# State-space step of a language-model tower: newest convolution tap on VectorE, halo inside the columns, skip through GpSimd, paired delta products, and the stage's schedule laid out anew

## The chip, the cores and the metric

One core of one Trainium2 chip runs the whole program in one launch. The metric is device time in microseconds, median of three runs. The core's engines each run their own instruction stream: TensorE (PE, with its weight loads shown as PEld), VectorE (DVE), ScalarE (ACT), GpSimd (POOL) and SyncE (SP), which issues the transfers here. Streams meet only at semaphores: an instruction that increments one, and a `wait_ge` in front of another.

## The reference, cut to what matters

The program embeds 4096 tokens (2 batches of 2048, 256 features), applies attention, then a bidirectional state-space layer (Mamba), then a feed-forward net. The change is in the state-space layer alone:

```python
xz = x @ in_w.T
xh, z = jnp.split(xz, 2, axis=-1)                    # 512 channels each
xp = jnp.pad(xh, ((0, 0), (D_CONV - 1, 0), (0, 0)))
xc = conv_b + sum((xp[:, k:k + L, :] * conv_w[:, k] for k in range(D_CONV)))   # 4 taps
xc = jax.nn.silu(xc)
proj = xc @ xproj_w.T                                # dt (16), Bm (16), Cm (16)
delta = jax.nn.softplus(dt @ dt_w.T + dt_b)
deltaA = jnp.exp(jnp.einsum('bld,dn->bldn', delta, A))
deltaBu = jnp.einsum('bld,bln->bldn', delta * xc, Bm)
# scan over time, 16 states: h = dA * h + dBu ; y = sum over n of h * c
y = ys.transpose(1, 0, 2) + xc * D_param             # the skip
y = y * jax.nn.silu(z)
return y @ out_w.T
```

It runs once forward and once on the flipped sequence, with other weights.

## The kernel before, in words

The stages stand one after the other: embedding and q/k/v, attention, its output with a layer norm, the state-space stage (function `mamba`, the only one whose body the change touches beyond a weight layout), and the output projection with the feed-forward net.

**Steps and slots.** `mamba` has STEPS = 16 steps: 2 directions, 2 batches, 4 chunks of CH = 512 time columns. A step has 64 *slots*, one per state n (16) and channel group i (4 groups of 128 channels). The main loop of each engine runs over the slots; slot k of step s is tile t = 64 s + k. The products of one slot are:

- ScalarE, `turn` (L1233): one quarter tb = i of the scaled copy `bu` for state n + 1, that is du transposed times the column of B. `bu` has NBU = 3 buffers, so this copy waits until state n − 2 has been injected whole. Then the exponential `da` (L1248), NDA = 5 buffers.
- TensorE, `inject` (L1118): four 128x128 transposes bring a group of `bu` into one of NX = 2 PSUM banks `ps_x`.
- VectorE: the scan (L1322) of 512 columns over `da` and `ps_x` into `hs` (8 buffers); on every fourth slot a small reduce (L1327) keeps the last column as `carry`, except in the last chunk of a sequence.
- GpSimd: `g = hs * cb` (L1047), NG = 4 buffers.
- TensorE, `add` (L1130), LAG = 4 slots later: four transposes that accumulate g into `ps_y`, one bank for each group, over the 16 states.

**Fills.** Between inject and add, TensorE makes the inputs of step s + 1 in pieces. Each piece is one *fill* of one of NA = 2 shared PSUM banks `ps_a`, and a fill waits (`evacuated`) until the fill two before it has been taken out. In the order of the data: XH (input projection, 2 matmuls per group, L1065), CONV (4 tap matmuls with diagonal weights `taps`, L1082, and three short ones over the 3 columns of `halo` from the chunk before, L1087), PROJ (4 matmuls, L1092), BT (16-row transposes, L1096), DELTA (one 16-row matmul per group, L1100), Z (gate projection, 2 matmuls per quarter, L1068) and DUT (transposes of `du`, L1106). YT (L1074) transposes the gated result of the step before the present one for storing. The skip xc * D is four matmuls per group with a diagonal `skips` into `ps_y` (L1136).

**What sets the order.** Three tables written by hand, PE_AT, ACT_AT and DVE_AT, say behind which slot an engine does which piece. ScalarE takes XH (L1173), YT (L1177), PROJ (L1181), Z (L1185) and DUT (L1187) out of PSUM; at SILU it applies Silu to all of `xc` (L1192) and to `zs` (L1197), with a table load before and after; at SOFTPLUS it does exp and log of two groups of `delta` (L1203, L1205). VectorE takes the convolutions (`take_conv`, L1263), caps delta (`cap`, L1272), joins it (`join`, L1279) and gates the finished step in slots 2 to 5 (`gate`, L1296). GpSimd makes `du` (`make_du`, L1034) after slot 44. Before the first slot, a prologue loads the weights, builds `taps` (L1303) and `skips` (L1306) on VectorE, and makes the inputs of step 0. Step 15 has no fills beside it.

Of the kernel before, what the change touches and what calls it, by code (L numbers as in the profile page):

```python
# [857 lines left out]
def mamba(nc, sem, dirs, win_scr, xp_scr, dtw_scr, xn_scr, y_scr, c_scr):  # L858

    with ExitStack() as ctx:  # L860
# [78 lines left out]
        parts = {j: KD if j < CONV or Z <= j < DUT else DC if j < YT else ND if j == PROJ else 1 for j in sequence}
        PE_FROM = {0: XH, 2: XH + 1, 4: XH + 2, 6: XH + 3,  # L940
                   8: CONV, 12: CONV + 1, 16: CONV + 2, 20: CONV + 3,
                   28: PROJ, 33: BT, 34: DELTA, 35: DELTA + 1, 40: DELTA + 2, 41: DELTA + 3,
                   44: YT, 45: YT + 1, 46: YT + 2, 47: YT + 3, 48: Z,
                   50: DUT, 51: DUT + 1, 52: DUT + 2, 53: DUT + 3, 54: Z + 1, 56: Z + 2, 58: Z + 3}
        PE_AT = {k + part: (j, part) for k, j in PE_FROM.items() for part in range(parts[j])}
        SKIP_AT = 5
        SILU, SOFTPLUS = FILLS, FILLS + 1
        ACT_AT = {5: XH, 7: XH + 1, 9: XH + 2, 11: XH + 3,
                  27: SILU, 35: PROJ, 37: BT, 39: SOFTPLUS, 45: SOFTPLUS + 1,
                  48: YT, 49: YT + 1, 50: YT + 2, 51: YT + 3, 53: Z,  # L950
                  54: DUT, 55: DUT + 1, 56: DUT + 2, 57: DUT + 3, 59: Z + 1, 61: Z + 2, 63: Z + 3}
        JOIN = FILLS
        DVE_AT = {11: CONV, 15: CONV + 1, 19: CONV + 2, 23: CONV + 3,
                  34: DELTA, 35: DELTA + 1, 37: JOIN, 38: JOIN + 1,
                  40: DELTA + 2, 41: DELTA + 3, 43: JOIN + 2, 44: JOIN + 3}
        DU_AT = 44
        GATE_AT = 2
# [632 lines left out]
```

## Time and profile before

| | us |
|---|---|
| runs shown | 3945.74, 3943.44, 3937.96 (median 3943.44) |
| profiled execution, its own time | 3942.12 |
| its span in the trace | 3940.3 |
| PE busy | 3642.9 (92% of the span) |
| DVE busy | 2970.8 (75%) |
| ACT busy | 2765.8 (70%) |
| POOL busy | 1451.6 (37%) |
| the state-space stage, from first scaled copies to last gate | about 1882 to 3613 |

The mean TensorE clock granted over the span was 0.963 of full speed. The busy share is an average over stages of different kinds, so the stage is read by itself: first one whole step against another, then one step in stretches that follow the tables, then the rows of one engine inside a stretch, where the distance between starts tells what an instruction costs in a full stream. In the trace's rows, several instructions of one kind in a row stand on one line with their count, and the duration is that from the first start to the last end.

### The profile page before, as it was taken

What the parts mean: (1) busy time and instruction counts of PE and PEld (TensorE: products, weight loads), DVE (VectorE), ACT (ScalarE), POOL (GpSimd) and SP (SyncE); (2) the same over time, 40 slices, a digit from 0 to 9 for tenths busy, and PEclk for the clock granted to TensorE, in tenths of its full rate; (3) what the DMA queues carried; (4) which work ended last, traced back from release to release, by engine and by line L of the source; (5) the groups of instructions that cost most, each with busy time, mean ns of one, the idle gap of its engine ahead of it and who ended that gap; (6) DMA issues with size and microseconds to landing.
All of it is one profiled execution on the core that took longest, in us unless ns stands there. A gap on an engine that the chain in (4) does not pass through costs nothing. (4 is left out here: it accounts for less than half of the span.)

```text
span 3940.3 us, 64166 instructions
## 1 busy us (share of the span) xinstructions
PE 3642.9 (92%) x20577; PEld 1970.5 (50%) x20577; DVE 2970.8 (75%) x3944; ACT 2765.8 (70%) x3830; POOL 1451.6 (37%) x1284
## 2 busy tenths in 40 slices
PE   7699999999999999945899999999999999996999
PEld 4223333233323333222677767777777777775554
DVE  5799999899989999333778888888888888886111
ACT  2246666666666666812888999999888989996232
POOL 3000000000000000000677877777777877786000
PEclk9789999999999999977999999999999999998999
DMA  5510101010100100042011111111111111113221
GB/s 136 150 42 4 41 4 41 4 42 16 30 22 23 38 7 4 5 138 81 33 44 55 60 55 55 59 63 53 52 47 54 60 55 55 49 55 102 81 92 49
DMA packets 121702, 202.32 MB, mean 51 GB/s; under 512 B 25392, under 2 KB 68368, under 8 KB 121456
## 3 DMA queue, kind: packets, MB, share of 16 engines
q1 hardware_dynamic: 101264, 173.97, 13.7%
q10 hardware_dynamic: 18656, 20.85, 1.7%
q0 software_dynamic: 1536, 4.20, 0.7%
q8 instruction: 158, 2.59, 0.3%
q14 instruction: 88, 0.72, 0.1%
HBM read 147.83 MB, written 50.72 MB: 50 GB/s over the span
## 5 line engine op out<-in xcount | busy, mean ns | idle before, releaser
L1047 POOL TENSOR_TENSOR m_g<-m_hs,m_cb 128x512 f32<-128x512 f32 x1024 | 1295.4, 1280 | 379.3 <-DVE m_hs L1322 376.3
L661 DVE TENSOR_REDUCE a_mx<-a_ps_m 128x1 f32<-128x512 f32 x2048 | 1311.8, 686 | 156.4 <-PE a_ps_m L520 139.2
L632 ACT ACTIVATE a_probs<-a_ps_s 128x1024 f32<-128x1024 f32 x1024 | 995.0, 1020 | 466.5 <-PE a_ps_s L557 465.9
L1322 DVE TENSOR_TENSOR_SCAN m_hs<-m_da,m_carry,m_ps_x 128x512 f32<-128x512 f32 x768 | 967.8, 1274 | 177.8 <-PE m_ps_x L1118 157.1
L1248 ACT ACTIVATE m_da<-m_delta,m_a_cur 128x512 f32<-128x512 f32 x1024 | 734.0, 717 | 102.1 <-DVE m_hs L1322 101.2
L520 PE MATMUL a_ps_m<-a_k,a_q 112*128 112x512 bf16 x2048 | 732.0, 394 | 41.9 <-DMA a_q<-q_scr 26.5
L1233 ACT ACTIVATE m_bu<-m_dut,m_bt 128x512 f32<-128x512 f32 x1024 | 730.8, 714 | 0.2
L1118 PEld LDWEIGHTS m_ps_x<-m_ident,m_bu 128*128 128x128 f32 x4096 | 494.6, 144 | 383.4 <-issue 302.0
L1118 PE MATMUL m_ps_x<-m_ident,m_bu 128*128 128x128 f32 x4096 | 635.0, 278 | 41.8 <-DVE m_hs L1322 28.8
L1130 PE MATMUL m_ps_y<-m_ident,m_g 128*128 128x128 f32 x4096 | 625.5, 276 | 14.0 <-POOL m_g L1047 14.0
L557 PE MATMUL a_ps_s<-a_q,a_k 115*128 115x512 bf16 (+1 forms) x2048 | 611.3, 381 | 1.4
L534 PE MATMUL a_ps_o<-a_probs,a_v 128*32 128x512 f32 x4096 | 546.4, 605 | 0.7 <-ACT a_probs L632 0.7
L520 PEld LDWEIGHTS a_ps_m<-a_k,a_q 112*128 112x128 bf16 (+1 forms) x2048 | 200.0, 98 | 670.9 <-DVE a_mx L661 271.0
L480 POOL CAST a_neg_parts<-a_neg 128x16 bf16<-128x16 f32 x32 | 6.3, 196 | 1411.8 <-DVE a_neg L664 1411.8
L1130 PEld LDWEIGHTS m_ps_y<-m_ident,m_g 128*128 128x128 f32 x4096 | 487.4, 143 | 18.8 <-POOL m_g L1047 18.3
L1322 DVE TENSOR_TENSOR_SCAN m_hs<-m_da,m_ps_x 128x512 f32<-128x512 f32 x256 | 309.7, 1216 | 99.4 <-PE m_ps_x L1118 73.9
L557 PEld LDWEIGHTS a_ps_s<-a_q,a_k 115*128 115x128 bf16 x2048 | 195.3, 98 | 216.4 <-ACT a_probs L632 39.3
L1082 PE MATMUL m_ps_a<-m_xh,m_taps 128*128 128x512 f32 (+3 forms) x512 | 260.2, 595 | 2.4 <-ACT m_xh L1173 2.4
L534 PEld LDWEIGHTS a_ps_o<-a_probs,a_v 128*32 128x32 f32 x4096 | 80.7, 108 | 207.3 <-issue 197.8
L1065 PE MATMUL m_ps_a<-m_xn,m_win 128*128 128x512 f32 x256 | 133.7, 609 | 24.1 <-DVE m_skips L1306 23.6
L1068 PE MATMUL m_ps_a<-m_win,m_xn 128*128 128x512 f32 x256 | 135.8, 617 | 6.6 <-DVE m_delta L1279 3.8
L1489 ACT ACTIVATE ffn_hid<-ffn_ps_g,ffn_b 128x512 f32<-128x512 f32 x64 | 43.2, 686 | 134.2 <-PE ffn_ps_g L1451 134.1
(154 smaller groups left out, 2461.4 us busy)
## 6 DMA issues: line engine op xcount, KB each, us to landing
m_cb<-c_scr SPq DMA_DIRECT2D x128, 512.0 KB, 3.7
y_scr<-m_ysb SPq DMA_DIRECT2D x16, 1024.0 KB, 6.7
ffn_y<-y_scr SPq DMA_DIRECT2D x16, 1024.0 KB, 10.2
a_k<-k_scr SPq DMA_DIRECT2D x224, 64.0 KB, 2.2
a_q<-q_scr SPq DMA_DIRECT2D x224, 64.0 KB, 2.6
m_xn<-xn_scr SPq DMA_DIRECT2D x16, 512.0 KB, 5.1
q_scr<-p_partsq SPq DMA_DIRECT2D x24, 256.0 KB, 2.4
k_scr<-p_partsk SPq DMA_DIRECT2D x24, 256.0 KB, 2.6
```

The source lines that it names most:

```text
L520: nc.tensor.matmul(bank(i), q_st[0:KQ, buf, bass.ds(c, 1), h, st * P:(st + 1) * P].rearrange("p c n -> p (c n)"), k_st[0:KQ, buf, h, tc * ...
L534: last = nc.tensor.matmul(ps_o[h * VW:(h + 1) * VW, :], v_st[:, buf, t, h], probs[:, t % 2, h], start=t == 0, stop=t == NT - 1)
L557: last = nc.tensor.matmul(ps_s[half][:, i], k_st[0:KQM, buf, 2 * half + i, t * P:(t + 1) * P], q_st[0:KQM, buf, bass.ds(c, 1), 2 * half + ...
L632: nc.scalar.activation(probs[:, t % 2, 2 * half:2 * half + 2], ps_s[half][:, :, :], ACT.Exp, scale=float(DK) ** -0.5).then_inc(exped, 1)
L661: nc.vector.reduce_max(mx[:, i // NC, i % NC:i % NC + 1], bank(i), AX.X).then_inc(m_maxed, 1)
L1047: nc.gpsimd.tensor_tensor(g[:, t % NG], hs[:, t % NHS], cb[:, quarter % 2, n % CQ], ALU.mult).then_inc(g_ok, 1)
L1082: last = nc.tensor.matmul(bank[:, here], taps[:, z, dt, DC - 1 - back], xh[:, dt, there], start=first, stop=final and p == 0)
L1118: last = nc.tensor.transpose(ps_x[:, t % NX, tb * P:(tb + 1) * P], bu[:, (s * DS + n) % NBU, tb, i * P:(i + 1) * P], ident[:, :])
L1130: last = nc.tensor.matmul(ps_y[:, i, tb * P:(tb + 1) * P], g[:, t % NG, tb * P:(tb + 1) * P], ident[:, :], is_transpose=True, start=n == 0 ...
L1233: nc.scalar.activation(bu[:, m % NBU, tb], dut[:, s % 2, tb], ACT.Copy, scale=bt[:, s % 2, tb, n:n + 1]).then_inc(bt_ok, 1)
L1248: nc.scalar.activation(da[:, t % NDA], delta[:, q, i], ACT.Exp, scale=a_cur[:, z, i, n:n + 1]).then_inc(da_ok, 1)
L1322: nc.vector.tensor_tensor_scan(hs[:, t % NHS, rev], da[:, t % NDA, rev], ps_x[:, t % NX, rev], carry[:, n, i:i + 1] if p else 0.0, ALU.mul ...
```

## The change

The diff, cut to its core:

```diff
-NDA, NHS, NG, NBU = 5, 8, 4, 3
+NDA, NHS, NG, NBU = 7, 8, 5, 3
+HB = DC - 1
...
-        xh = sb("xh", [P, ND, CH], FP32)
-        halo = sb("halo", [P, ND, DC - 1], FP32)
+        xh = sb("xh", [P, ND, HB + CH + HB], FP32)
+        skip = sb("skip", [P, CH], FP32)
...
+        PE_AT = {XH: (-8, -7), XH + 1: (-6, -5), XH + 2: (-3, -2), XH + 3: (0, 1),
...
+        ACT_AT = {XH: -3, XH + 1: -1, XH + 2: 2, XH + 3: 5, SILU: 24, YT: 25, YT + 1: 26, YT + 2: 28, YT + 3: 29,
...
+        SKIP_AT = (2, 5, 8, 13)
...
+        def by_dve(m):
+
+            return m % 2 == 1
...
-                    sp.dma_start(wdt[:, z], dtw_scr[z]).then_inc(w_in, 16)
+                    for first in (X_DT, X_DT2):
+                        sp.dma_start(wdt[first:first + R, z], dtw_scr[z]).then_inc(w_in, 16)
...
+                    if n == SKIP_AT[i]:
+                        if s or i:
+                            pool.wait_ge(skipped, s * ND + i)
+                        nc.gpsimd.tensor_scalar(skip[:, :], xc[:, s % 2, i], cols[:, where(s)[0], 2, i:i + 1], None, ALU.mult).then_inc(skip_ok, 1)
...
-                        for tap in range(DC - 1 if p and final else 0):
...
+                        back = part + 1
+                        start = HB + back if z else HB - back
+                        last = nc.tensor.matmul(bank, taps[:, z, dt, DC - 1 - back], xh[:, dt, start:start + CH], start=first, stop=final)
...
-                        last = nc.tensor.matmul(bank, wdt[:, z, dt * P:(dt + 1) * P], proj[X_DT:X_DT + R, q], start=True, stop=True)
+                        rows = slice(X_DT2, X_DT2 + R) if dt % 2 else slice(X_DT, X_DT + R)
+                        last = nc.tensor.matmul(bank, wdt[rows, z, dt * P:(dt + 1) * P], proj[rows, q], start=True, stop=True)
...
-                    if n == SKIP_AT:
+                    if n == SKIP_AT[i] + 1:
+                        pe.wait_ge(skip_ok, s * ND + i + 1)
                         for tb in range(NTB):
-                            nc.tensor.matmul(ps_y[:, i, tb * P:(tb + 1) * P], xc[:, s % 2, i, tb * P:(tb + 1) * P], skips[:, where(s)[0], i],
-                                             start=False, stop=False)
...
+                            last = nc.tensor.matmul(ps_y[:, i, tb * P:(tb + 1) * P], skip[:, tb * P:(tb + 1) * P], ident[:, :],
+                                                    is_transpose=True, start=False, stop=False)
...
-                    nc.scalar.activation(xc[:, s % 2], xc[:, s % 2], ACT.Silu).then_inc(x_ok, 1)
+                    for dt in range(ND):
+                        last = nc.scalar.activation(xc[:, s % 2, dt], xc[:, s % 2, dt], ACT.Silu, bias=cols[:, where(s)[0], 0, dt:dt + 1])
...
+                    if by_dve(m) and tb == NTB - 1:
+                        return
...
-                    nc.vector.tensor_scalar(xc[:, q, j - CONV], ps_a[:, f % NA], cols[:, z, 0, j - CONV:j - CONV + 1], None, ALU.add
+                    nc.vector.scalar_tensor_tensor(out=xc[:, q, dt], in0=xh[:, dt, HB:HB + CH], scalar=conv_w[:, z, dt, DC - 1:DC],
+                                                   in1=ps_a[:, f % NA], op0=ALU.mult, op1=ALU.add).then_inc(conved, 1)
...
+                    nc.vector.tensor_scalar(bu[:, m % NBU, NTB - 1], dut[:, s % 2, NTB - 1], bt[:, s % 2, NTB - 1, n:n + 1], None, ALU.mult
+                                            ).then_inc(bt_dve, 1)
```

In words:

- The newest tap leaves TensorE: `take_conv` multiplies and adds it in the operation that empties the bank. The bias goes into Silu, which becomes four calls, one a group. The three old columns stand in the same row as the new ones (`xh`, 518 wide), so the short halo matmuls go, and a CONV fill has 3 matmuls.
- The skip is multiplied by GpSimd, one operation of 512 columns a group, and TensorE adds it by four transposes.
- The weights of DELTA stand on two groups of rows (0 to 15 and 96 to 111); two DELTA fills follow one another behind slots 35 and 40. PROJ has 112 output rows instead of 80.
- Of the 64 scaled copies of a step VectorE makes 8 (quarter 3 of every odd state), behind slot 1 of the state before.
- `da` has 7 buffers, `g` 5. The input weights are loaded in two halves with a semaphore each, and the prologue waits for 16 loads instead of 14.
- All three tables are new. On TensorE, XH moves to slots 56 to 62 of the step before that and slots 0 and 1, CONV ends at slot 18 (was 23), YT stands at slots 20, 21, 24, 25 (was 44 to 47), PROJ at 26 to 29, the first Z at 30, 31, BT at 32, the other Z at 46 to 51 and DUT at 52 to 55. On ScalarE, SILU stands at 24 (was 27) and the YT takes at 25, 26, 28, 29 (were 48 to 51).

How the instructions stand now is shown at three places, in rows of the order of the built program.

TensorE, before, slots 23 and 24: the last CONV fill with its halo, then the first slot with a skip (L1118 is inject, L1130 add):

```order
L1082 MATMUL m_ps_a<-m_xh,m_taps 128x509
L1087 MATMUL m_ps_a<-m_halo,m_taps 128x3
L1087 MATMUL m_ps_a<-m_halo,m_taps 128x2
L1087 MATMUL m_ps_a<-m_halo,m_taps 128x1
L1118 MATMUL m_ps_x<-m_ident,m_bu 128x128 x4
L1130 MATMUL m_ps_y<-m_ident,m_g 128x128 x4
L1136 MATMUL m_ps_y<-m_skips,m_xc 128x128 x4
```

TensorE, changed, from the YT fill of slot 24 to the first PROJ matmul of slot 26 (L1148 is inject, L1160 add, L1108 YT, L1120 PROJ):

```order
L1108 MATMUL m_ps_a<-m_ident,m_zs 128x128 x4
L1148 MATMUL m_ps_x<-m_ident,m_bu 128x128 x4
L1160 MATMUL m_ps_y<-m_ident,m_g 128x128 x4
L1108 MATMUL m_ps_a<-m_ident,m_zs 128x128 x4
L1148 MATMUL m_ps_x<-m_ident,m_bu 128x128 x4
L1160 MATMUL m_ps_y<-m_ident,m_g 128x128 x4
L1120 MATMUL m_ps_a<-m_xc,m_wxp 112x512
```

Where convolution and skips stood, two YT fills now stand between the last convolution and PROJ, and each of them needs a bank that ScalarE has emptied of the YT fill two before.

ScalarE, before, from the exponential of slot 27 to that of slot 28 (L1192 and L1197 are the Silu calls, L1213 the second table load):

```order
L1248 ACTIVATE m_da<-m_delta,m_a_cur 128x512
L1192 ACT_TABLE_LOAD
L1192 ACTIVATE m_xc<-m_xc 128x2048
L1197 ACTIVATE m_zs<-m_zs 128x2048
L1213 ACT_TABLE_LOAD
L1233 ACTIVATE m_bu<-m_dut,m_bt 128x512
L1248 ACTIVATE m_da<-m_delta,m_a_cur 128x512
```

ScalarE, changed, from the exponential of slot 24 to the second YT take behind slot 26 (L1276 is the scaled copy, L1291 the exponential, L1214 the YT take):

```order
L1291 ACTIVATE m_da<-m_delta,m_a_cur 128x512
L1230 ACT_TABLE_LOAD
L1230 ACTIVATE m_xc<-m_xc,m_cols 128x512 x4
L1236 ACTIVATE m_zs<-m_zs 128x2048
L1252 ACT_TABLE_LOAD
L1276 ACTIVATE m_bu<-m_dut,m_bt 128x512
L1291 ACTIVATE m_da<-m_delta,m_a_cur 128x512
L1214 ACTIVATE m_ysb<-m_ps_a 128x512
L1276 ACTIVATE m_bu<-m_dut,m_bt 128x512
L1291 ACTIVATE m_da<-m_delta,m_a_cur 128x512
L1214 ACTIVATE m_ysb<-m_ps_a 128x512
```

The Silu block stands three slots earlier than it did, and the first two YT takes now stand right behind it.

VectorE, before, slots 2 to 6 (L1322 is the scan, L1296 the gate, L1327 the reduce):

```order
L1296 TENSOR_TENSOR m_zs<-m_ps_y,m_zs 128x4x128
L1322 SCALAR_TENSOR_TENSOR m_hs<-m_da,m_carry,m_ps_x 128x512
L1327 TENSOR_REDUCE m_carry<-m_hs 128x4
L1296 TENSOR_TENSOR m_zs<-m_ps_y,m_zs 128x4x128
L1322 SCALAR_TENSOR_TENSOR m_hs<-m_da,m_carry,m_ps_x 128x512
L1296 TENSOR_TENSOR m_zs<-m_ps_y,m_zs 128x4x128
L1322 SCALAR_TENSOR_TENSOR m_hs<-m_da,m_carry,m_ps_x 128x512
L1296 TENSOR_TENSOR m_zs<-m_ps_y,m_zs 128x4x128
L1322 SCALAR_TENSOR_TENSOR m_hs<-m_da,m_carry,m_ps_x 128x512 x2
```

VectorE, changed, slots 1 to 6 (L1373 is the scan, L1355 the scaled copy, L1340 the gate, L1378 the reduce, L1307 the convolution take):

```order
L1355 TENSOR_SCALAR m_bu<-m_dut,m_bt 128x512
L1373 SCALAR_TENSOR_TENSOR m_hs<-m_da,m_carry,m_ps_x 128x512
L1340 TENSOR_TENSOR m_zs<-m_ps_y,m_zs 128x4x128
L1373 SCALAR_TENSOR_TENSOR m_hs<-m_da,m_carry,m_ps_x 128x512
L1378 TENSOR_REDUCE m_carry<-m_hs 128x4
L1340 TENSOR_TENSOR m_zs<-m_ps_y,m_zs 128x4x128
L1373 SCALAR_TENSOR_TENSOR m_hs<-m_da,m_carry,m_ps_x 128x512
L1340 TENSOR_TENSOR m_zs<-m_ps_y,m_zs 128x4x128
L1373 SCALAR_TENSOR_TENSOR m_hs<-m_da,m_carry,m_ps_x 128x512
L1340 TENSOR_TENSOR m_zs<-m_ps_y,m_zs 128x4x128
L1373 SCALAR_TENSOR_TENSOR m_hs<-m_da,m_carry,m_ps_x 128x512
L1307 SCALAR_TENSOR_TENSOR m_xc<-m_xh,m_conv_w,m_ps_a 128x512
```

Beside the four gates VectorE now has a scaled copy and the first convolution take in these slots.

## Rows read from the trace of the kernel before

**Rows 1.** Windows, steps 0 and 1: us; busy of PE, PEld, DVE, ACT, POOL; PEclk; DMA share, GB/s:

```profile
1882.00:1995.30 113.30, 105.25 (x657) 78.93 (x656) 86.98 (x92) 100.86 (x157) 84.53 (x67) 0.96 0.10 34
1995.30:2107.80 112.50, 107.73 (x685) 81.15 (x684) 93.32 (x97) 99.73 (x157) 86.11 (x69) 0.97 0.16 53
```

**Rows 2.** Windows, step 5: slots 0–7, 8–19, 20–23, 24–31, 32–45, 46–63:

```profile
2434.80:2448.30 13.50, 13.50 (x80) 9.39 (x78) 12.59 (x15) 12.46 (x23) 10.77 (x10) 1.00 0.24 80
2448.30:2471.10 22.80, 22.80 (x141) 16.54 (x139) 17.76 (x19) 17.53 (x27) 15.96 (x13) 1.00 0.14 47
2471.10:2478.70 7.60, 7.60 (x49) 5.55 (x47) 5.99 (x8) 4.90 (x7) 5.15 (x5) 1.00 0.01 2
2478.70:2492.60 13.90, 13.90 (x106) 11.63 (x105) 10.53 (x12) 13.81 (x18) 9.50 (x9) 1.00 0.10 38
2492.60:2516.00 23.40, 19.73 (x134) 14.35 (x133) 22.58 (x25) 22.32 (x36) 17.90 (x15) 1.00 0.14 48
2516.00:2544.60 28.60, 27.11 (x188) 21.32 (x187) 23.39 (x23) 28.60 (x51) 26.72 (x22) 1.00 0.22 74
```

**Rows 3.** Timeline of PE, step 5, slots 23 to 25 (start, us, then the instruction):

```profile
2476.36 1.02 PE L1082 MATMUL m_ps_a<-m_xh,m_taps 128*128 128x509 f32 x2
2477.21 0.72 PE L1087 MATMUL m_ps_a<-m_halo,m_taps 128*128 128x3 f32 x6
2477.80 0.63 PE L1118 MATMUL m_ps_x<-m_ident,m_bu 128*128 128x128 f32 x4
2478.27 0.60 PE L1130 MATMUL m_ps_y<-m_ident,m_g 128*128 128x128 f32 x4
2478.71 1.06 PE L1136 MATMUL m_ps_y<-m_skips,m_xc 128*128 128x128 f32 x8
2479.60 0.60 PE L1118 MATMUL m_ps_x<-m_ident,m_bu 128*128 128x128 f32 x4
```

**Rows 4.** Timeline of DVE, step 5:

```profile
2507.12 0.73 DVE L1272 TENSOR_SCALAR m_delta<-m_ps_a,m_cols 128x512 f32<-128x512 f32 x1
2507.76 1.27 DVE L1322 TENSOR_TENSOR_SCAN m_hs<-m_da,m_carry,m_ps_x 128x512 f32<-128x512 f32 x1
...
2539.61 4.79 DVE L1322 TENSOR_TENSOR_SCAN m_hs<-m_da,m_carry,m_ps_x 128x512 f32<-128x512 f32 x4 [0.26 <-PE m_ps_x L1118]
...
2544.62 2.54 DVE L1322 TENSOR_TENSOR_SCAN m_hs<-m_da,m_carry,m_ps_x 128x512 f32<-128x512 f32 x2
```

**Rows 5.** Timeline of DVE in the prologue, the building of taps:

```profile
1812.48 3.22 DVE L1303 TENSOR_SCALAR m_taps<-m_ident,m_conv_w 128x128 f32<-128x128 f32 x16 [21.39 <-DMA m_wdt<-dtw_scr]
```

**Rows 6.** Timeline of ACT, before step 0 and in step 5:

```profile
1878.13 3.16 ACT L1233 ACTIVATE m_bu<-m_dut,m_bt 128x512 f32<-128x512 f32 x5
...
2447.70 0.60 ACT L1173 ACTIVATE m_xh<-m_ps_a 128x512 f32<-128x512 f32 x1 [0.43 <-PE m_ps_a L1065]
2448.19 0.71 ACT L1233 ACTIVATE m_bu<-m_dut,m_bt 128x512 f32<-128x512 f32 x1
...
2476.55 1.28 ACT L1192 ACT_TABLE_LOAD   x1
2478.76 1.91 ACT L1192 ACTIVATE m_xc<-m_xc 128x2048 f32<-128x2048 f32 x1 [0.93 <-DVE m_xc L1263]
2480.58 1.89 ACT L1197 ACTIVATE m_zs<-m_zs 128x2048 f32<-128x2048 f32 x1
```

**Rows 7.** Timeline of POOL, step 5, from the making of du:

```profile
2515.46 4.98 POOL L1034 TENSOR_TENSOR m_du<-m_delta,m_xc 128x512 f32<-128x512 f32 x4
2520.41 12.41 POOL L1047 TENSOR_TENSOR m_g<-m_hs,m_cb 128x512 f32<-128x512 f32 x10
```

**Rows 8.** Timeline of PE, step 1, from the transposes of B to the second DELTA pair:

```profile
2054.87 0.39 PE L1096 MATMUL m_ps_a<-m_ident,m_proj 16*128 16x16 f32 x4 [0.60 <-ACT m_proj L1181]
...
2058.93 2.07 PE L1100 MATMUL m_ps_a<-m_proj,m_wdt 16*128 16x512 f32 x2
```

**Rows 9.** Windows, step 1, ahead of the second of these rows:

```profile
2057.50:2058.90 1.40, 1.40 (x8) 1.10 (x6) 1.31 (x2) 1.40 (x3) 1.18 (x1) 0.52 0.00 0
```

More of the change, by code:

```diff
@@ L34 @@
 ND = DI // P
-X_DT, X_B, X_C = 0, 32, 64
-XPW = X_C + DS
+X_DT, X_B, X_C, X_DT2 = 0, 32, 64, 96
+XPW = X_DT2 + R
 FF, RK = 1024, 64
@@ L927, in mamba, with due, scaled_by_act @@
         takes = {x: f + 1 for f, x in enumerate(by_act)}
+        def due(at, slot):
+            found = [(u, j) for j, k in at.items() for u in range(STEPS + 2) if (u - 1) * TILES + k == slot]
+            return sorted(found, key=lambda x: x[1])
+        def by_dve(m):
+            return m % 2 == 1
+        def scaled_by_act(m):
+            return (m + 1) * NTB - (m + 1) // 2
         def evacuated(eng, f):
@@ L937, in evacuated @@
                 eng.wait_ge(taken, takes[u, j])
[L939 to L957, printed above, removed]
         with nc.Block() as block:
@@ L1077, in fill @@
                         if dt == 0 and first:
[L1078 removed]
+                            pe.wait_ge(taps_ok, z + 1)
                             pe.wait_ge(taken, takes[s, XH + ND - 1])
[L1080 to L1088 removed]
+                        back = part + 1
+                        start = HB + back if z else HB - back
+                        last = nc.tensor.matmul(bank, taps[:, z, dt, DC - 1 - back], xh[:, dt, start:start + CH], start=first, stop=final)
                     elif j == PROJ:
@@ L1151, in _ @@
                         add(t - LAG)
-                    if t < LAST and k in PE_AT and (s + 1, PE_AT[k][0]) in number:
-                        fill(s + 1, *PE_AT[k])
+                    if t < LAST:
+                        for part in range(DC):
+                            for u, j in due({j: k[part] for j, k in PE_AT.items() if part < len(k)}, t):
+                                if (u, j) in number:
+                                    fill(u, j, part)
                 for j in range(YT, PROJ):
@@ L1223, in _ @@
                 nc.scalar.activation(a_cur[:, :], a_cur[:, :], ACT.Copy, scale=-1.0).then_inc(a_ok, 1)
-                for k in sorted(ACT_AT):
-                    stage_a(0, ACT_AT[k])
+                for slot in range(-2 * TILES, 0):
+                    for u, j in due(ACT_AT, slot):
+                        stage_a(u, j)
                 def turn(m, tb):
@@ L1329, in _ @@
                         gate(s - 1, k - GATE_AT)
-                    if s + 1 < STEPS and k in DVE_AT:
-                        stage_a(s + 1, DVE_AT[k])
+                    for u, j in due(DVE_AT, t):
+                        if u < STEPS:
+                            stage_a(u, j)
+                    if i == 1 and by_dve(s * DS + n + 1) and s * DS + n + 1 < STEPS * DS:
+                        turn(s * DS + n + 1)
                 for i in range(ND):
```

125 lines of the change are left out of this document (76 added, 49 removed).

## The prediction

> **What bounds the kernel now.** I read the stage by steps, then one step by stretches, then the rows inside a stretch. The sum is made against the profiled execution, 3942.1 us; the median of the runs is 3943.4, so the two are used as one. Runs shown differ by 7.8 us, 0.2% of the time: what is smaller than that counts here as no change.
>
> Sixteen steps of about 110 us make the state-space stage; the first takes 113.3 [rows 1]. In step 5 the six stretches add up to 109.8 us, and no engine bounds all of them [rows 2]: TensorE is busy for every microsecond of slots 0 to 31 (13.50, 22.80, 7.60, 13.90), VectorE has 22.58 of 23.40 in slots 32 to 45, and ScalarE 28.60 of 28.60 in slots 46 to 63, with GpSimd at 26.72. So each stretch is costed by itself, by the engine that ends last there.
>
> The prices are distances between starts in a full stream, or long rows divided by their counts.
> - TensorE: four transposes .44 (inject to add, 2477.80 is followed by 2478.27 and 2478.71), so a slot without a fill .88; a part of a fill 0.86 (2476.36 to 2477.21); a halo group .59 (2477.21 to 2477.80); a skip .89 (2478.71 to 2479.60) [rows 3].
> - VectorE: a scan (4.79 − 1.27)/3 = 1.17; four scans with their reduce 5.01, so .33 for the reduce; an operation that reads PSUM .64 (2507.12 to 2507.76) [rows 4].
> - ScalarE: a scaled copy (3.16 − .71)/4 = .61 [rows 6], an exponential the same, since both are 512 columns; a take .49 (2447.70 to 2448.19); table load 1.28; Silu of 2048 columns 1.82 for xc, 1.89 for z [rows 6].
> - GpSimd: a product g (12.41 − 1.28)/9 = 1.24; du 4.98 [rows 7].
>
> **The change, stretch by stretch.**
>
> *Prices that no row shows.* A Silu of 512 columns: at least a quarter of 1.82, at most the .71 that a copy lasts; I take .61, as for the copy of the same size, so four calls cost 2.45. A scaled copy on VectorE: 16 products of 128 columns took 3.22, .20 each [rows 5], and that is the lower bound for 512; the PSUM operation's .64 is the upper; I take .46, since 512 columns from SBUF lie nearer to the second row in size but have the faster source. The skip by GpSimd: .6 (half a g, as it reads one operand) to 1.24; four cost 2.4 to 5.0 a step, beside 84.5 to 86 busy of 110 [rows 1], so they lie under other work. The convolution take with a second operand: .64, like the other operations from PSUM. DELTA in pairs: two matmuls wholly side by side, or as now; TensorE has 3.7 us idle in that stretch [rows 2], so it is worth nothing, at worst .3 a step.
>
> *Slots 0 to 7: 13.5 → 13.9.* TensorE loses six of its eight XH parts and gets three tap matmuls, 11.3; VectorE ends last: eight scans 9.4, two reduces .66, four gates and the convolution that is moved here 5 × .64, one copy .46, together 13.7, and .2 for the meeting of two engines.
>
> *Slots 8 to 19: 22.8 → 18.7.* TensorE: 12 × .88 + 9 tap matmuls × .86 + one skip .44 = 18.7 (before: 12 tap matmuls, three halo groups, no skip: 22.6). VectorE comes to 17.9 (12 scans, three reduces, three convolutions, two copies) and becomes nearly as late.
>
> *Slots 20 to 23: 7.6 → 5.0.* The last convolution is gone; two transposed fills come. VectorE: 4 × 1.17 + .33 = 5.0; TensorE 4.4.
>
> *Slots 24 to 31: 13.9 → 18.5.* TensorE's own work: 8 × .88, YT .88, PROJ four and Z two parts × .86, a skip .44: 13.5, as before. But the third YT fill, at slot 24, needs the bank of the first, and that is taken on ScalarE behind the whole Silu block. The block cannot start early: ScalarE's copy at slot 24 rewrites a `bu` buffer whose last reader is the injection of slot 19. From there: copy .61, exponential .61, table 1.28, four Silu 2.45, Silu of z 1.9, table 1.3, copy and exponential 1.2, take .5 to .6: 10.0 us. TensorE gets from that injection to the fill in about 6.3, and waits 3.7. Then YT at slot 25 waits .3 for its take, and PROJ, which needs the third YT's bank (taken behind slot 28 on ScalarE), 1.0. Stalls of 5.0 in all. VectorE stalls with it: scan 25 needs an exponential that stands behind the block. The block used to end beside skip matmuls (24 to 27) that waited for nothing of it.
>
> *Slots 32 to 45: 23.4 → 23.8.* VectorE: 14 × 1.17 + 3 × .33 + 8 × .64 + 2 × .46 = 23.4, .9 more than its 22.58 now; half of its present .8 idle stays, as the softplus chain between caps and joins is the same.
>
> *Slots 46 to 63: 28.6 → 29.3.* ScalarE gets lighter: four YT takes go, two go out of 36 copies and exponentials, two XH takes come. TensorE gets the six parts of XH: 18 × .88 + 12 × .86 + 5 × .44 = 28.4. GpSimd makes du (4.98) first and 18 g (22.3), with one skip, 27.9 to 28.5; its lag behind du leaves TensorE a wait at slot 49. I add .9, between nothing and TensorE's whole idle time of 1.5 now.
>
> The sum is 109.2 against 109.8: −.6 a step, −8 over 14 steps. **Step 0** has no gates and no YT in either version, so the stall at 24 is less, and its clock was .96: I take −10, between −4 (the present step's 113.3 coming down to 109) and −13. **The prologue**: eight of 32 taps and the eight skip diagonals go (16 × .20 = −3.2), the taps wait for two loads more and Silu costs .6 more; Z's weights no longer hold XH up: +1, with ±3 kept. Step 15 has no fills and stays. On SP's queue the first half of the second direction's weights is put ahead of loads of C in step 6, but waits only for XH parts that are then filled; the earlier YT frees the store of y, which stood in front of the next load of C. Both are hidden: the queue moved 81 GB/s at most in step 5 [rows 2]. **Forecast: 3942 − 8 − 10 + 1 = 3925 us**, by itself 3905 to 3945.
>
> **The rivals.**
>
> *A. The stall at slot 24 is hidden.* If ScalarE got to its Silu block earlier than the injection of slot 19, or if the scans behind ran on, slots 24 to 31 would take 13.5. For it: `da` has seven buffers now. Against it: the copy's wait is not touched by that. −5.0 × 14: 3855 us. Chance .12.
>
> *B (slower). The stall lets TensorE's clock fall.* In step 1 TensorE waited .60 us for a take, then ran transposes of 16 rows [rows 8]; the granted clock then stood at .52, the lower of its two levels, 1.2 instead of 2.4 GHz [rows 9], a DELTA row took 2.07 there [rows 8], and that step took 112.5 us against 109.8 [rows 1, 2], 2.7 more. The changed kernel puts a wait of about 3.7 us in front of slots where TensorE is the bound, in every step, behind six slots with transposes alone. If two slots with a fill then run at double time, that is 2 × 1.74 = 3.5 a step: 3925 + 49 = 3974 us. It decides from 1.25 us a step upwards (17 us over 14 steps): below that the kernel is still no slower than now. Against it: step 5 has 3.7 us of idle TensorE in slots 32 to 45 at a granted clock of 1.00 [rows 2]. Chance .22.
>
> *C. VectorE's copies collide with GpSimd.* The copies are the first operations in these slots in which VectorE reads and writes SBUF alone, in float32 with one scalar, beside GpSimd's g of 1.24 us [rows 7], which runs 26.72 of 28.60 us in slots 46 to 63 [rows 2]. If each of the four or five copies in stretches bound by VectorE waits for a running g, up to 1.24 each, that is 4 to 5 us a step: about 3990. In the trace scans beside g keep their 1.17 with no gap [rows 4, 7], but a scan reads PSUM as its second operand, so it does not settle it. Chance .07. The Trainium skill's page "SBUF — State Buffer", section "Who interferes with whom", says just this: such a one-input VectorE operation may take the port pair that it shares with GpSimd for its whole instruction, and whoever comes second waits. By that rule the forecast would move to C's time when GpSimd is first, or GpSimd alone would lose eight times .46 when VectorE is first, which is hidden. No run shown so far has such a pair side by side in this stage.
>
> *D. The change does less than it says.* If the halo columns or the skip's semaphore bound the convolution or the adds, the 4 us of slots 8 to 19 shrink. The halo copy is three columns wide and ScalarE has 5 us to spare there (17.53 of 22.80) [rows 2]; a microsecond a step lost so would give 3925 + 14 = 3939, inside the forecast's range and its chance.
>
> **How the numbers follow.** Forecast .59, A .12, B .22, C .07. The range leaves out A's full size and C, 19 in 100: from 3880 (half of A beyond the lower end of the forecast's own range, less what step 0 may give) to 3980 (B with two slow fills and half a microsecond a step of error in the prices). Faster by over 0.2% (below 3934): A and three quarters of the forecast, .57. Within 0.2%: the upper quarter of the forecast and the mildest part of B, .17. Slower: the rest of B, and C, .26.
>
> **What would show it.** Right: in the changed profile a steady step of about 109; slots 8 to 19 near 18.7; TensorE idle of 3 to 4 us in front of a YT fill at slot 24, released by ScalarE's take L1214, and a second wait in front of PROJ; a VectorE copy L1355 of .46; slots 46 to 63 bound by TensorE with an idle time released by GpSimd. Wrong: no wait at slot 24 (A); a granted clock near .5 in slots 24 to 31 of most steps (B); copies L1355 of over 1 us (C); slots 46 to 63 below 28 or above 31.

## The result and the profile after

The changed kernel takes 3934.67 us (median of 16 runs, 3928.61 to 3941.03) against 3945.32 of the kernel before (16 runs): ratio 0.9978, interval 0.9971 to 0.9985, a gain of 10.7 us by the medians (0.27%), 0.22% by the ratio. The forecast was 3925, 17 us below the profiled execution. The sign was right, the mechanism mostly, the size not: between half (8.3 us, by the profiled executions) and not quite two thirds (by the medians) of the gain came. The profiled execution takes 3933.78 us, its span is 3931.4, 8.9 shorter than before.

First the page's busy times of the changed kernel, then its windows as in [rows 2]: step 5 in the same six stretches, step 15 up to the last gate, and step 0:

```profile
PE 3530.5 (90%) x19905; PEld 1886.6 (48%) x19905; DVE 3017.5 (77%) x4056; ACT 2686.5 (68%) x3762; POOL 1554.6 (40%) x1349
```

```profile
2423.40:2437.40 14.00, 13.09 (x79) 8.79 (x79) 13.50 (x17) 12.01 (x20) 10.34 (x9) 1.00 0.25 77
2437.40:2456.30 18.90, 18.90 (x125) 14.26 (x124) 18.17 (x21) 13.54 (x22) 17.24 (x14) 1.00 0.16 56
2456.30:2461.30 5.00, 4.15 (x33) 3.28 (x31) 4.95 (x6) 4.97 (x7) 4.43 (x4) 1.00 0.01 2
2461.30:2479.50 18.20, 15.20 (x88) 11.73 (x88) 10.94 (x12) 16.68 (x28) 12.24 (x11) 0.91 0.10 30
2479.50:2503.60 24.10, 18.81 (x132) 13.95 (x130) 23.84 (x28) 20.99 (x33) 19.25 (x16) 1.00 0.13 46
2503.60:2533.10 29.50, 27.94 (x188) 21.78 (x188) 24.45 (x27) 26.35 (x46) 28.92 (x24) 1.00 0.23 72
3515.50:3609.50 94.00, 74.35 (x552) 60.34 (x551) 89.91 (x80) 73.65 (x115) 88.89 (x70) 0.98 0.15 51
1881.80:1987.70 105.90, 94.34 (x607) 70.08 (x606) 89.91 (x100) 96.35 (x154) 91.05 (x72) 0.98 0.11 36
```

The six stretches were forecast at 13.9, 18.7, 5.0, 18.5, 23.8 and 29.3; they are 14.0, 18.9, 5.0, 18.2, 24.1 and 29.5. TensorE has lost 112 us of busy time over the whole kernel and the step, by these windows, only 0.1: what slots 8 to 23 gain (6.5 us) slots 24 to 31 give back (4.3), and the rest goes in small pieces.

The wait behind slots 24 to 31 stands where the forecast put it. ScalarE from the copy of slot 24 to the first YT take, with the third take, then TensorE (start, us, instruction):

```profile
2454.10 0.72 ACT L1276 ACTIVATE m_bu<-m_dut,m_bt 128x512 f32<-128x512 f32 x1 [1.50 <-PE m_ps_x L1148]
2454.73 0.71 ACT L1291 ACTIVATE m_da<-m_delta,m_a_cur 128x512 f32<-128x512 f32 x1
2455.46 1.28 ACT L1230 ACT_TABLE_LOAD   x1
2456.75 2.57 ACT L1230 ACTIVATE m_xc<-m_xc,m_cols 128x512 f32<-128x512 f32 x4
2459.22 1.90 ACT L1236 ACTIVATE m_zs<-m_zs 128x2048 f32<-128x2048 f32 x1
2461.14 1.28 ACT L1252 ACT_TABLE_LOAD   x1
...
2463.67 0.57 ACT L1214 ACTIVATE m_ysb<-m_ps_a 128x512 f32<-128x512 f32 x1
...
2467.69 0.58 ACT L1214 ACTIVATE m_ysb<-m_ps_a 128x512 f32<-128x512 f32 x1
```

```profile
2464.30 0.66 PE L1108 MATMUL m_ps_a<-m_ident,m_zs 128*128 128x128 f32 x4 [3.30 <-ACT m_ysb L1214]
...
2466.02 1.10 PE L1108 MATMUL m_ps_a<-m_ident,m_zs 128*128 128x128 f32 x4
...
2468.62 1.06 PE L1120 MATMUL m_ps_a<-m_xc,m_wxp 128*112 128x512 f32 x2
```

ScalarE's copy waits for an injection (1.50 us, the one of slot 19), and from its start to the end of the take are 10.1 us (forecast 10.0). TensorE waits 3.30 for that take (forecast 3.7). Then the same transposes last 1.10 instead of .66. Three windows of the changed kernel show the clock granted in the wait and behind it.

```profile
2461.30:2464.30 3.00, 0.00 (x1) 0.00 (x1) 1.15 (x1) 2.99 (x5) 3.00 (x4) 1.00 0.00 0
2464.30:2465.30 1.00, 1.00 (x9) 1.00 (x10) 0.00 (x0) 1.00 (x2) 1.00 (x1) 0.99 0.15 61
2465.30:2468.60 3.30, 3.30 (x17) 3.12 (x16) 2.14 (x3) 3.30 (x7) 1.41 (x2) 0.50 0.46 140
```

TensorE does nothing for 3 us, starts again at the upper level (0.99), and a microsecond later is granted .50, the lower level of 1.2 GHz, for 3.3 us. That is rival B's event. Its price was small here: it fell on transposes before PROJ, which by the forecast was to wait 1.3 us more anyway. PROJ began 14.5 us after the copy's start; the bank that it needs was free with the end of the third YT take at 2468.27, so the slow transposes held it up by at most .35 us.

**Where the 8 us are missing.** By the distances of first scans and the last gate, in the two traces (the last gate of the kernel before ends at 3617.2, where the stage's end was put at about 3613):

| piece | before | after | forecast | measured |
|---|---|---|---|---|
| up to the first scan | 1882.0 | 1881.8 | +1 | −.2 |
| step 0 | 113.3 | 105.9 | −10 | −7.4 |
| steps 1 to 14 | 1533.0 | 1527.8 | −8 | −5.2 |
| step 15 | 88.9 | 94.0 | 0 | +5.1 |
| what follows | 323.1 | 321.9 | 0 | −1.2 |

By these pieces the kernel gained 8.9 us where 17 were forecast: step 15, step 0 and steps 1 to 14 fell short by 5.1, 2.6 and 2.8, and the first and the last piece gave back 1.2 each.

The largest miss is the last step. The windows of step 15 before, and GpSimd's and VectorE's rows of its beginning after:

```profile
3528.30:3617.20 88.90, 75.04 (x568) 62.54 (x568) 81.18 (x72) 78.08 (x123) 80.91 (x66) 0.98 0.16 54
```

```profile
3511.43 8.71 POOL L1074 TENSOR_TENSOR m_g<-m_hs,m_cb 128x512 f32<-128x512 f32 x7
3521.76 1.28 POOL L1074 TENSOR_TENSOR m_g<-m_hs,m_cb 128x512 f32<-128x512 f32 x1 [1.62 <-DVE m_hs L1373]
...
3532.57 1.73 POOL L1079 TENSOR_SCALAR m_skip<-m_xc,m_cols 128x512 f32<-128x512 f32 x1
3534.27 16.28 POOL L1074 TENSOR_TENSOR m_g<-m_hs,m_cb 128x512 f32<-128x512 f32 x13
```

```profile
3517.81 2.62 DVE L1355 TENSOR_SCALAR m_bu<-m_dut,m_bt 128x512 f32<-128x512 f32 x1
```

Without fills, TensorE and ScalarE have room in step 15 (busy 74.35 and 73.65 of 94.00 us). GpSimd and VectorE had 8 us to spare in the kernel before, busy 80.91 and 81.18 of 88.90: 64 products at 1.24 us alone make 79. Now GpSimd has four skip products more and VectorE eight copies, and they are busy 88.89 and 89.91. They also hold each other up: the copy that starts under the run of seven g lasts 2.62 us instead of .46, and GpSimd then waits 1.62 for the scan behind it.

### The profile page after: what moved, and what is told of

Its sections match the earlier page's. It is cut to its first block and busy times, and to the rows that moved or that the text cites. A ratio compares the mean times of both kernels' runs of the same rounds, so it can differ in the third digit from the quotient of the medians.

```text
span 3931.4 us, 63129 instructions
## 1 busy us (share of the span) xinstructions
PE 3530.5 (90%) x19905; PEld 1886.6 (48%) x19905; DVE 3017.5 (77%) x4056; ACT 2686.5 (68%) x3762; POOL 1554.6 (40%) x1349
## 3 DMA queue, kind: packets, MB, share of 16 engines
q1 hardware_dynamic: 101328, 174.16, 13.9%
## 5 line engine op out<-in xcount | busy, mean ns | idle before, releaser
L1373 DVE TENSOR_TENSOR_SCAN m_hs<-m_da,m_carry,m_ps_x 128x512 f32<-128x512 f32 x768 | 960.3, 1270 | 152.7 <-PE m_ps_x L1148 123.8
L1148 PE MATMUL m_ps_x<-m_ident,m_bu 128*128 128x128 f32 x4096 | 636.5, 279 | 100.8 <-DVE m_hs L1373 84.5
L1291 ACT ACTIVATE m_da<-m_delta,m_a_cur 128x512 f32<-128x512 f32 x1024 | 720.8, 712 | 3.1 <-DVE m_hs L1373 3.1
L1276 ACT ACTIVATE m_bu<-m_dut,m_bt 128x512 f32<-128x512 f32 x896 | 638.5, 713 | 92.4 <-PE m_ps_x L1148 92.1
L1148 PEld LDWEIGHTS m_ps_x<-m_ident,m_bu 128*128 128x128 f32 x4096 | 483.8, 142 | 435.1 <-issue 331.4
L1160 PE MATMUL m_ps_y<-m_ident,m_g 128*128 128x128 f32 x4096 | 630.1, 277 | 28.5 <-POOL m_g L1074 27.2
L1160 PEld LDWEIGHTS m_ps_y<-m_ident,m_g 128*128 128x128 f32 x4096 | 485.9, 143 | 41.2 <-POOL m_g L1074 35.4
L1373 DVE TENSOR_TENSOR_SCAN m_hs<-m_da,m_ps_x 128x512 f32<-128x512 f32 x256 | 306.9, 1213 | 82.4 <-PE m_ps_x L1148 50.1
L1116 PE MATMUL m_ps_a<-m_xh,m_taps 128*128 128x512 f32 x384 | 195.8, 596 | 2.1 <-ACT m_xh L1210 2.1
L1475 PE MATMUL ffn_ps_h<-ffn_wo,ffn_y 128*128 128x256 f32 x512 | 115.2, 386 | 22.4 <-DMA ffn_h<-h_scr 22.4
```

Source lines behind the costliest of these rows:

```text
L1148: last = nc.tensor.transpose(ps_x[:, t % NX, tb * P:(tb + 1) * P], bu[:, (s * DS + n) % NBU, tb, i * P:(i + 1) * P], ident[:, :])
L1160: last = nc.tensor.matmul(ps_y[:, i, tb * P:(tb + 1) * P], g[:, t % NG, tb * P:(tb + 1) * P], ident[:, :], is_transpose=True, start=n == 0 ...
L1276: nc.scalar.activation(bu[:, m % NBU, tb], dut[:, s % 2, tb], ACT.Copy, scale=bt[:, s % 2, tb, n:n + 1]).then_inc(bt_ok, 1)
L1291: nc.scalar.activation(da[:, t % NDA], delta[:, q, i], ACT.Exp, scale=a_cur[:, z, i, n:n + 1]).then_inc(da_ok, 1)
L1373: nc.vector.tensor_tensor_scan(hs[:, t % NHS, rev], da[:, t % NDA, rev], ps_x[:, t % NX, rev], carry[:, n, i:i + 1] if p else 0.0, ALU.mul ...
L1475: last = nc.tensor.matmul(ps_h[:, t], y[:, buf, k, t * P:(t + 1) * P], wo[:, k], start=k == 0, stop=k == NY - 1)
```

## The experiments

Ten kernels, each compared with the kernel before on the same chip. All are edits of the changed kernel; ytfirst27nc, bt33 and bt33last build on ytfirst27. Stretches are means over the six steps like step 5 (2, 5, 6, 9, 10, 13); for the changed kernel they are 13.99, 18.59, 5.00, 18.42, 24.15, 29.46, together 109.62. On the chips of these runs the kernel before took 3940.8 to 3943.2 us in the median, against 3945.3 beside the changed kernel, so differences of under 5 us from the changed kernel's 3934.67 are read from the traces and not from the times.

**late24** and **late27**: YT back to its old place, and then the Silu block too (late27 has SILU: 27 in the last line). XH, CONV, PROJ, Z and their takes move with it; the edit is cut here.

```diff
...
-                 YT: (20,), YT + 1: (21,), YT + 2: (24,), YT + 3: (25,), PROJ: (26, 27, 28, 29),
...
+                 PROJ: (28, 29, 30, 31), BT: (33,), DELTA: (35,), DELTA + 1: (35,), DELTA + 2: (40,), DELTA + 3: (40,),
+                 YT: (44,), YT + 1: (45,), YT + 2: (46,), YT + 3: (47,), Z: (48, 49), Z + 1: (50, 51),
...
+        ACT_AT = {XH: 1, XH + 1: 3, XH + 2: 5, XH + 3: 7, SILU: 24,
...
```

> The YT fills are put back to slots 44 to 47, behind them all four Z and DUT, XH in the last four slots and the first four, CONV at 6 to 18, PROJ at 28 to 31; the Silu block of ScalarE stays behind slot 24. Theory (TensorE's wait in slots 24 to 26 is for the bank of the YT fill, whose take stands behind the Silu block): slots 24 to 31 fall from 18.5 to between 14 and 15.5 us, what is left being VectorE's wait for the exponential of slot 25; a step takes about 105.5 and the kernel about 3880 us. Rival (the Silu block alone starves the scans, the bank does not matter): slots 24 to 31 stay at 17 to 18.5 and the time within 10 us of the changed kernel's 3934.

> As late24, with the Silu block behind slot 27 instead of 24. Theory (at slot 27 ScalarE has made three more exponentials ahead of the block, since the copies of slots 24 to 27 all wait for the same injection, that of slot 19): VectorE's wait shrinks to about 1.4 us, slots 24 to 31 take 12 to 13 us, a step about 104, the kernel about 3860. Rival (the place of the block does not matter, only its length): the same as late24 within 6 us.

late24: slots 24 to 31 fall to 15.2, as the theory said, but the kernel takes 3931.7 us (ratio 0.9972, 0.9960 to 0.9983), as the changed kernel does, and not the 3880 expected. What was won is lost elsewhere: slots 8 to 19 take 20.0, 32 to 45 24.9, 46 to 63 30.8. The moved fills are the likely reason; how much each costs is not tested. late27: 12.7 there, and 3891.95 us (0.9875, 0.9858 to 0.9891); the total of 3860 was missed by the same three stretches. The rows of late27's step 5, slots 24 to 31 and 46 to 63:

```profile
2449.66:2462.34 12.68, 11.25 (x75) 8.45 (x76) 10.94 (x12) 12.65 (x18) 12.11 (x11) 1.00 0.12 41
2486.66:2517.50 30.84, 29.33 (x198) 22.77 (x197) 25.83 (x26) 27.24 (x49) 29.43 (x24) 1.00 0.23 70
```

Against 18.20 the step saves 5.5 in one stretch and loses 1.3 in the other; and TensorE's clock is 1.00 in slots 24 to 31, where there is no long wait. The rival of late27 falls: with YT away, the place of the block is worth 40 us (3931.7 to 3891.95).

**only27**: one entry of one table.

```diff
-        ACT_AT = {XH: -3, XH + 1: -1, XH + 2: 2, XH + 3: 5, SILU: 24, YT: 25, YT + 1: 26, YT + 2: 28, YT + 3: 29,
+        ACT_AT = {XH: -3, XH + 1: -1, XH + 2: 2, XH + 3: 5, YT: 25, YT + 1: 26, SILU: 27, YT + 2: 28, YT + 3: 29,
```

> The changed kernel with one entry of one table moved: ScalarE's Silu block behind slot 27 instead of 24, so that two of the four YT takes stand ahead of it and two behind. Theory (what ends last is the chain of banks through ScalarE's order: PROJ needs the bank of the third YT fill, whose take still stands behind the block): the wait moves from the YT fill of slot 24 to PROJ at slot 26 and ends at the same time, 14 us after the injection of slot 19; slots 24 to 31 stay between 17.5 and 19, the kernel within 10 us of 3934. Rival (the place of the Silu block alone decides, as between late24 and late27): 35 to 45 us faster than the changed kernel.

It took 3957.3 us (1.0035, 1.0023 to 1.0048), slower than the kernel before, where within 10 us of 3934 was expected. The place of the wait is the theory's, the size is not:

```profile
2475.91 2.05 PE L1120 MATMUL m_ps_a<-m_xc,m_wxp 128*112 128x512 f32 x2 [4.66 <-ACT m_ysb L1214]
```

```profile
2477.70:2481.10 3.40, 3.40 (x11) 2.25 (x10) 1.44 (x2) 3.40 (x6) 0.73 (x1) 0.50 0.00 0
```

PROJ waits 4.66 us for the take of the third YT, which still stands behind the block. But now the lower clock falls on PROJ, where TensorE is the bound: one part of PROJ (x2 in the row) lasts 2.05 instead of 1.06, the stretch 20.4 instead of 18.4. This is rival B at three fifths of its price (2.0 us a step instead of 3.5), and above the 1.25 us a step from which rival B reckoned the kernel to be slower than before. The rival (the block's place alone) falls.

**ytfirst27**, **bt33**: all takes of YT ahead of the block, which stands at 27 (bt33 has BT at 33 on TensorE and PROJ at 32 on ScalarE instead).

```diff
-                 YT: (20,), YT + 1: (21,), YT + 2: (24,), YT + 3: (25,), PROJ: (26, 27, 28, 29),
-                 Z: (30, 31), BT: (32,), DELTA: (35,), DELTA + 1: (35,), DELTA + 2: (40,), DELTA + 3: (40,),
+                 YT: (20,), YT + 1: (21,), YT + 2: (22,), YT + 3: (23,), Z: (24, 25), PROJ: (27, 28, 29, 30),
+                 BT: (32,), DELTA: (35,), DELTA + 1: (35,), DELTA + 2: (40,), DELTA + 3: (40,),
...
-        ACT_AT = {XH: -3, XH + 1: -1, XH + 2: 2, XH + 3: 5, SILU: 24, YT: 25, YT + 1: 26, YT + 2: 28, YT + 3: 29,
-                  PROJ: 33, Z: 35, BT: 36, SOFTPLUS: 39, SOFTPLUS + 1: 45,
+        ACT_AT = {XH: -3, XH + 1: -1, XH + 2: 2, XH + 3: 5, YT: 24, YT + 1: 25, YT + 2: 26, YT + 3: 27, SILU: 27,
+                  Z: 28, PROJ: 33, BT: 36, SOFTPLUS: 39, SOFTPLUS + 1: 45,
```

> The changed kernel with all four YT fills at slots 20 to 23 and all four takes ahead of the Silu block, which stands behind slot 27; the first Z fill at 24 and 25, PROJ at 27 to 30. XH, CONV and slots 46 to 63 stay as they are. Theory (no bank is held across the block, and no other stretch pays for it): slots 24 to 31 take 14 to 15.5 us, slots 8 to 19 and 46 to 63 stay at 18.6 and 29.5, a step takes 105.5 to 106.5, the kernel 3880 to 3895. Rival (the four takes only move the block later by their own length, and VectorE starves as long as now): slots 24 to 31 at 17 or more, the kernel within 15 us of 3934.

> As ytfirst27, with the BT fill one slot later (33) and ScalarE's take of PROJ one slot earlier (32). Theory (in ytfirst27 TensorE stood 1.7 us at slot 32 for that take, and its clock then fell in slots 40 to 43): slots 32 to 45 fall from 26.2 to 24.2 to 24.8, a step takes 105.5 to 106, the kernel 3865 to 3880. Rival (the scans wait for ScalarE's exponentials there anyway): slots 32 to 45 stay over 25.5, the kernel within 8 us of ytfirst27.

ytfirst27: 3894.15 us (0.9871, 0.9854 to 0.9887), a step of 107.4. Slots 24 to 31 take 14.15, slots 8 to 19 and 46 to 63 stay (18.60, 29.45): the theory holds there. The step was to take 106.5 at most; slots 32 to 45 went to 26.2, and two rows of its step 5 bear on that:

```profile
2465.45 0.39 PE L1124 MATMUL m_ps_a<-m_ident,m_proj 16*128 16x16 f32 x4 [1.72 <-ACT m_proj L1218]
...
2478.37 1.77 PE L1129 MATMUL m_ps_a<-m_proj,m_wdt 16*128 16x512 f32 x2 [0.47 <-DVE m_delta L1323]
```

ScalarE is no longer ahead of TensorE there, so a take that used to be early is late, and TensorE stood for it 1.72 us. Then, behind a second short wait, two DELTA rows last 1.77 instead of 1.12: the clock granted over the stretch is .87 here, against 1.00 in the changed kernel. bt33 moves that fill and that take by one slot each: slots 32 to 45 take 24.8, a step 106.0, the kernel 3878.94 us (0.9839, 0.9823 to 0.9855), all within what was expected. The rest of the loss, 24.8 against 24.15, stays: in its step 5 the clock still stands at .93 over this stretch.

**nocopy**, **ytfirst27nc**, **bt33last**: the copies on ScalarE again, in all steps, or in step 15 alone (bt33last returns `m % 2 == 1 and m < (STEPS - 1) * DS`).

```diff
-            return m % 2 == 1
+            return False
...
```

> The changed kernel with all 64 scaled copies on ScalarE. Theory (VectorE's copies cost .46 us each, and up to 1.15 where GpSimd's product is running, and lie on VectorE's path in slots 0 to 7 and 32 to 45; ScalarE has room): slots 0 to 7 lose .5, slots 32 to 45 lose 1 to 1.5, step 15 loses 2 to 4, the kernel is 15 to 28 us faster, 3907 to 3920. Rival (ScalarE needs the relief behind the Silu block and in slots 46 to 63): 0 to 15 us slower than 3934.

> As ytfirst27, with all 64 scaled copies on ScalarE. Theory (the copies on VectorE cost about what they save ScalarE; step 15 alone gains, as nocopy showed 3.3 us there): within 8 us of ytfirst27. Rival (with the wait for the bank gone, ScalarE's block ends last, and each copy that it gets back delays the scans): 8 us or more slower than ytfirst27.

> As bt33, with the eight scaled copies of step 15 on ScalarE again. Theory (in step 15 GpSimd is the bound, and VectorE's copies and GpSimd's products hold each other up there): step 15 loses 2.5 to 3.5 us, nothing else changes. Rival (the copies of step 15 lie in VectorE's slack): step 15 within 1 us of bt33.

nocopy: 3930.6 us (0.9964, 0.9952 to 0.9975), not told apart from the changed kernel, so both its theory (15 to 28 us faster) and its rival fall. A steady step is the same, 109.9: slots 32 to 45 win .2, slots 24 to 31 lose .8, where in its step 5 ScalarE makes one copy more ahead of the third YT take, which ends .6 us later. Of the steps like step 5 and step 15, only step 15 gains, 90.7 instead of 94.0. ytfirst27nc: 3890.5 us (0.9862, 0.9846 to 0.9879), within 4 of ytfirst27. bt33last: 3870.8 us (0.9820, 0.9804 to 0.9836); its step 15 takes 90.3 against bt33's 94.4, 4.1 less where 2.5 to 3.5 was expected. The medians differ by 8.1 us; what is beyond the 4.1 no stretch of the two traces shows. So the copies cost about what they save, except in the last step, where they cost 3 to 4 us.

**noskip**: GpSimd's product on 4 columns; the rest of the skip is left out of the result.

```diff
...
-nc.gpsimd.tensor_scalar(skip[:, :], xc[:, s % 2, i], cols...
+nc.gpsimd.tensor_scalar(skip[:, 0:4], xc[:, s % 2, i, 0:4], cols...
```

> The changed kernel with GpSimd's skip product on 4 of 512 columns (the rest of the skip is left out of the result); the transposes and waits stay. Theory (the skip product, 1.6 us instead of the at most 1.24 forecast, makes GpSimd the bound in step 15 alone): step 15 loses 4 to 6 of its 94.0 us, a steady step less than .5, the kernel 4 to 10 us faster. Rival (GpSimd also ends last in slots 46 to 63, behind du): a steady step loses 1.3 or more, the kernel over 20 us faster.

3928.9 us (0.9969, 0.9957 to 0.9982). Step 15, then its counterpart in nocopy:

```profile
3515.05:3603.86 88.81, 71.66 (x552) 59.06 (x552) 87.60 (x80) 72.48 (x114) 83.71 (x70) 1.00 0.16 54
```

```profile
3516.15:3606.87 90.72, 75.49 (x552) 60.57 (x552) 81.98 (x72) 78.90 (x126) 88.29 (x71) 0.98 0.16 53
```

Step 15 is back at the 88.9 of the kernel before, and a steady step keeps its 109.62 to the hundredth. The skip product is paid in the last step alone, and the rival falls: GpSimd is busy 28.92 of 29.50 us in slots 46 to 63 of the changed kernel, yet with less work there the stretch stays at 29.47. The two losses of step 15 (5.2 by the skip, 3.3 by the copies) sum to more than the 5.1, so they overlap: with the skip gone VectorE is busy 87.60 of 88.81 us, with the copies gone GpSimd 88.29 of 90.72, and either is then nearly the whole step.

**fourtaps**: the newest tap back on TensorE.

```diff
...
-        taps = sb("taps", [P, 2, ND, DC - 1, P], FP32)
+        taps = sb("taps", [P, 2, ND, DC, P], FP32)
...
-                        back = part + 1
+                        back = part
...
-                    nc.vector.scalar_tensor_tensor(out=xc[:, q, dt], in0=xh[:, dt, HB:HB + CH], scalar=conv_w[:, z, dt, DC - 1:DC],
...
+                    nc.vector.tensor_scalar(xc[:, q, dt], ps_a[:, f % NA], 0.0, None, ALU.add).then_inc(conved, 1)
...
```

> The changed kernel with the newest tap back on TensorE (four tap matmuls a group at slots 4 to 19, the take on VectorE only moves the bank). Theory (a tap part is .86 of TensorE's time in slots 8 to 19, where TensorE ends last): slots 8 to 19 go from 18.6 to 21.3, later stretches as they are, a step 2.7 to 3.5 longer, the kernel 38 to 50 us slower than 3934. Rival (with the wait behind the Silu block as the bound, the taps were hidden beside it, and their removal earned little): less than 20 us slower.

3976.6 us (1.0083, 1.0061 to 1.0104), 42 slower than the changed kernel. A step takes 112.9, 3.3 more; slots 8 to 19 take 20.6, where 21.3 was expected, so 2.0 us of it lie there, and slots 24 to 31 (19.3) and 32 to 45 (24.8) are longer too, where they were to stay. The total is the theory's, and the rival falls: this part alone earns about four times what the whole change does, while in the changed kernel slots 24 to 31 give back 4.5 us a step (18.4 against 13.9 before).

## Why the prediction missed its size

By its own steps:

- **Slots 0 to 63 of step 5**: the six stretches are within .3 us each, and the sum is 109.7 where 109.2 was forecast. For slots 24 to 31 that is in part luck: in place of the wait of 1.3 us forecast ahead of PROJ, TensorE spent the time on transposes at the lower clock. Half a microsecond in the sum is most of a gain of .6: the difference of two sums of 110 is far less certain than its terms.
- **"−.6 a step, −8 over 14 steps"**: this term came to −5.2. It carried step 5 to all steps, and the steps are of several kinds. In steps 3, 7 and 11 the next chunk begins a sequence, so the kernel before had no halo matmuls to lose. Step 11 before in slots 8 to 19, 20 to 23 and 24 to 31, then after:

```profile
3104.75:3125.80 21.05, 21.05 (x123) 14.63 (x122) 17.16 (x15) 17.02 (x27) 15.49 (x13) 1.00 0.15 51
3125.80:3132.73 6.93, 6.93 (x42) 4.83 (x41) 5.70 (x6) 5.47 (x8) 5.12 (x5) 1.00 0.00 1
3132.73:3146.59 13.86, 13.86 (x105) 11.59 (x104) 10.23 (x9) 13.71 (x18) 10.09 (x9) 1.00 0.13 39
```

```profile
3093.22:3111.59 18.37, 18.37 (x120) 13.94 (x120) 17.40 (x18) 13.17 (x22) 16.84 (x13) 1.00 0.18 58
3111.59:3116.28 4.69, 4.58 (x39) 3.93 (x37) 4.69 (x6) 4.68 (x6) 4.46 (x4) 1.00 0.01 2
3116.28:3135.40 19.12, 15.15 (x89) 11.82 (x88) 10.58 (x10) 17.59 (x29) 12.58 (x11) 0.91 0.09 29
```

  Slots 8 to 23 gain 4.9 here instead of 6.5, and slots 24 to 31 lose 5.3: the three steps became 1.3 us longer in the mean. With the six steps like step 5 at −.2 each, steps 4, 8 and 12 at −.9, step 1 at −3.0 (its stretch at the lower clock [rows 9] is gone) and step 14 at −2.1, the sum is −5.1, against −5.2 in the table.
- **"Step 15 has no fills and stays"** is the step that failed most: +5.1 us where nothing was put. The forecast laid GpSimd's skip under a step of 110 us, where it is hidden, and did not ask what four skips and eight copies do to the one step of 88.9 us, in which GpSimd and VectorE are busy for 81 us each. noskip (88.8) and nocopy (90.7) show what each costs there.
- **Step 0**: −7.4, inside its bounds of −4 to −13, above the value taken; its slots 24 to 31 took 14.7 even without YT, since a scan still waits 2.25 us for an exponential behind the block.
- **What follows the stage, and the prologue**: each was 1.2 us better than forecast (−1.2 and −.2, where 0 and +1 were put); where that came from no run shows.
- **The prices**: the Silu of 512 columns was right (2.57 for four), the copy on VectorE too where it is alone (.46). Of DELTA's two pairs in step 5 the first lies side by side (1.13 us for both), the second does not: its second fill waits for a bank. Neither was put into the sum. The queue moved 80 GB/s at most in step 5, not 81; nothing hangs on it. The skip by GpSimd is outside its bounds: 1.61 us where at most 1.24 was thought possible, on the assumption that one operand cannot cost more than two.
- **The rivals**: A did not happen. B's fall of the clock did, behind slot 24 of every step from 1 to 14, at a net cost of at most .35 us in step 5; only27 shows it at 2.0. C happened in part: a copy that starts under a running g waits, in some slots, and nocopy shows that in a steady step the copies cost no more than they save. D did not: slots 8 to 19 took 18.9 where 18.7 was forecast.

## What to carry to other kernels

A stage's sum is made for every kind of step, the first, the last and the ones at a boundary among them: an engine that is hidden in the steady step can be the bound in the last. Where two PSUM banks go round, the order of the takes on the engine that empties them is part of the critical path: everything that one of them stands behind is in series with the engine that fills. Here that order was worth more than the largest piece of work whose removal was tested: with the takes ahead of the Silu block (bt33) the same operations take 3878.9 us, 1.6% less than the kernel before and about 55 us less than the changed kernel, against 42 us for the newest tap. The old columns in `xh` and the pairs of DELTA were not undone by themselves.
